# Two input layouts in one piece per partition, and another order of a kernel's first instructions

## The chip, the core and the metric

The kernel runs on one core of one Trainium2 chip. The metric is the device time of one execution in microseconds (us). Engines are named as in the profile: PE is TensorE (matmuls; PEld its weight loads), DVE is VectorE, ACT is ScalarE, POOL is GpSimd, SP issues transfers; a "q" behind an engine's name is its instruction queue.

## What is computed

Two decoder layers on `x` (8 batches x 100 tokens x 512), float32:

```python
x = x + _L0_xattn_ref(_layernorm(x), ctx_512, Wq, Wkv_expand, Wout)   # 16 heads, causal
x = x + _L0_ffn_ref(_layernorm(x), Wg, W1, W2, W3)                    # 8 experts, top 2
x = x + _L1_xattn_ref(_layernorm(x), ctx_512, ...)                    # 361 keys, latent
x = x + _L1_ffn_ref(_layernorm(x), w_gate_up, w_down)                 # int8-like rounding

def _layernorm(x, axis=-1, eps=1e-05):
    m = jnp.mean(x, axis=axis, keepdims=True)
    v = jnp.var(x, axis=axis, keepdims=True)
    return (x - m) / jnp.sqrt(v + eps)
# in _L0_xattn_ref, latent_kv = ctx_512, of which the causal mask lets only the first 100 keys count
qp = q @ Wq.T
k, v = jnp.split(latent_kv @ Wkv_expand.T, 2, axis=-1)
```

Only the start of the first layer's attention is touched by the change.

## The kernel before

Each engine has its own instruction list, written out by hand, and semaphores join them. B = 8 batches, T = 100 tokens, D = 512, KC = 4 chunks of 128. The tokens lie on partitions: `X` is 100 x 8 x 512.

Float32 products are made of three fast matmuls (`mm3`, L148 to L150): each operand is split into a rounded part "hi" and the remainder "lo", and hi*hi, hi*lo and lo*hi are added up in PSUM. ACT makes hi with a cast, DVE makes lo with a subtraction.

The start, up to the first attention scores:

- SP (L605 to L616, then `load_plain`, L618) issues, on one queue and in this order: x in two halves of four batches, the 128x128 identity, the mask, the turned context (`ctx_t`), and the weights Wkv (512 KB), Wq and Wout (1 MB each); then the table `route` (100 rows of 2.4 KB), `wg`, and 256 KB blocks of `w_gate_up` in rows of 2 KB on 128 partitions, whose maxima DVE takes later (`dve_maxima`, L1937).
- DVE takes the statistics of each batch (L72) when the half with it has landed, then the moments (L77), variance plus epsilon (`veps`, L79), ACT takes the square root (`ln_act`, L86), DVE the reciprocal (L81).
- Per batch b: DVE normalises (`normalise`, L128) into one of two buffers, PE turns it (`ln_transposes`, L114) into PSUM bank 4 or 5, ACT casts it (`ln_high`, L119), DVE takes the remainder (`ln_low`, L124). The turning of batch b waits for `ln_low` of batch b-2.
- PE makes V of batch v = b-2 (L148 to L150, 128x512) behind the turning of batch b, and ACT copies it out (L1092). The first V waits for the lo parts of context and Wkv, `A["wlo"]` at 2; V of batch v waits for the copy of V of batch v-2.
- The weights' split: ACT's `act_split(k)` (L1077), DVE's `split(k)` (L1931); k is 0 context, 1 Wkv, 2 Wq, 3 Wout. Before, ACT runs split 0, split 1, the square root, split 2, and then the loop over batches; DVE runs both `normalise`, split 0, split 1, the loop, and then split 2, twelve maxima in two groups, the copy of K group 1 (L1849), split 3, the copy of K group 3 and so on. ACT runs split 3 behind the last V copy, then its copies of K groups 0, 2, 4 (L990).
- PE goes on with eight K groups (L148 to L150, 128x400); group 4 waits for ACT's copy of group 0, group 5 for DVE's copy of group 1.
- POOL waits for identity and mask, casts both, and fills `V` with ones (L819, 100x4224), then waits for `route` and `wg`.

Of the kernel before, what the change touches and what calls it, by code (L numbers as in the profile page):

```python
# [17 lines left out]
B, T, D = 8, 100, 512  # L18
KC = D // 128
LN_EPS = 1e-5  # L20
NH0, HD0, LAT = 16, 32, 128
# [28 lines left out]
NP1 = NH0 // 2  # L50
# [16 lines left out]
def layer_norm_steps(X, stats, mv, veps, std, rstd, s, ph):  # L67


    def batch(dve, n):  # L70

        dve.bn_stats(one(stats, n), one(X, n)).then_inc(s["stats"], 1)  # L72

    def vector(dve):
        dve.wait_ge(s["stats"], B * (ph + 1))
        for b in range(B):
            dve.bn_aggr(mv[:, b, :], stats[:, b, :]).then_inc(s["moments"], 1)  # L77
        dve.wait_ge(s["moments"], B * (ph + 1))
        dve.tensor_scalar(veps[:, :], mv[:, :, 1], LN_EPS, None, ALU.add).then_inc(s["var"], 1)  # L79
        dve.wait_ge(s["std"], ph + 1)  # L80
        dve.reciprocal(rstd[:, :], std[:, :]).then_inc(s["rstd"], 1)  # L81
        dve.wait_ge(s["rstd"], ph + 1)

    def scalar(act):
        act.wait_ge(s["var"], ph + 1)
        act.activation(std[:, :], veps[:, :], ACT.Sqrt).then_inc(s["std"], 1)  # L86

    return batch, vector, scalar
# [7 lines left out]
def build_kernel(nc, x, ctx_t, wq0_t, wkv0_t, wout0_t, ident_d, mask_d, wg_t, w12_d, w3_d, route_d,  # L96
                 ctxn_d, cos_d, sin_d, foldq_d, krt_d, foldp_d,
                 wup_d, wdown_d, wupt_d, wdownt_d, out):
    with ExitStack() as top:
# [3 lines left out]
        def sems(phase, names):  # L103
            return {n: sem(f"{phase}_{n}") for n in names.split()}
# [12 lines left out]
        def ln_high(act, ph, b, xh):  # L117
            act.wait_ge(LN["xnt"], B * ph + b + 1)
            act.copy(xh[:, :, b * T:(b + 1) * T], TP[b % 2]).then_inc(LN["hi"], 1)  # L119

        def ln_low(dve, ph, b, xh, xl):
            dve.wait_ge(LN["hi"], B * ph + b + 1)
            t = slice(b * T, (b + 1) * T)
            dve.tensor_tensor(xl[:, :, t], TP[b % 2], xh[:, :, t].bitcast(F32), ALU.subtract).then_inc(LN["lo"], 1)  # L124

        def normalise(dve, ph, b):
            wait(dve, LN["xnt"], B * ph + b - 1)
            dve.tensor_scalar(xn[:, b % 2, :], X[:, b, :], mv[:, b, 0:1], rstd[:, b:b + 1],  # L128
                              ALU.subtract, ALU.mult).then_inc(LN["xn"], 1)
# [3 lines left out]
        def wait(e, s, v):  # L133

            if isinstance(v, int):
                if v > 0:
                    e.wait_ge(s, v)
            elif v.min_val >= 0:
                e.wait_ge(s, v)
            else:  # L140
                count = e.alloc_register(f"count{next(numbers)}")
                e.reg_alu(count, v, 0, ALU.max)
                e.wait_ge(s, count)
                e.free_register(count)
# [9 lines left out]
        X = sb("X", [T, B, D])  # L154
# [27 lines left out]
        XH = sa("xnT_hi", [128, KC, NCX], F32R)  # L182
        XL = sa("xnT_lo", [128, KC, NCX], F32R)
        RAW_CTX, RAW_WKV, RAW_WQ, RAW_WO = 0, NCX, NCX + 2 * D, NCX + 2 * D + KC * D
        RAW_N = RAW_WO + KC * D
        raw0 = sa("raw0", [128, RAW_N])
        hi0 = sa("hi0", [128, RAW_N], F32R)
        lo0 = sa("lo0", [128, RAW_N], F32R)
        mask_f = sa("mask_f", [T, T])
        maskb = sa("maskb", [T, T], BF16)  # L190
# [169 lines left out]
        for b in range(B):  # L360
# [23 lines left out]
        A = sems("a", "x x2 consts wctx wwkv wwq wwo "  # L384
                      "cast whi wlo vones vps vsb qk qsb ksb sc mx_wgh sub_wgl exp_wuh pt ptsb_wul pv_xtl rs onorm ot oh ol op res")

        E = sems("e", "consts wghi_ex wglo_diff gate gating picked ranks route cast_pad xnst "
                      "w12 xs0 xs1 w30 w31 xtp xth gps ups silu h htp ht yps yb ys0 ys1 x")
# [6 lines left out]
        FOLDQ = [C["fq0"]] * 3 + [A["wctx"], A["wwkv"], A["wwq"], A["wwo"], E["consts"]]  # L395
        XS, W3S = [E["xs0"], E["xs1"]], [E["w30"], E["w31"]]

        def part(t, at, *dims):
            n = int(np.prod(dims))
            v = t[:, at:at + n]  # L400
            if len(dims) == 2:
                return v.rearrange("p (a b) -> p a b", a=dims[0])
            return v

        def turned_round(a):

            return (a + KC * D) % RAW_N
# [10 lines left out]
        ln_batch, ln_vec, ln_act = layer_norm_steps(X, stats, mv, veps, std, rstd, LN, 0)  # L418
        lnf_batch, lnf_vec, lnf_act = layer_norm_steps(X, stats, mv, veps, std, rstd, LN, 3)
        lnc_batch, _, _ = layer_norm_steps(X, stats, mv, veps, std, rstd, LN, 2)  # L420

        def lnc_moments(dve, h):
# [179 lines left out]

        @block.sync
        def _(sp):
            xr = x.rearrange("b t d -> t b d")  # L605
            sp.dma_start(X[:, 0:B // 2, :], xr[:, 0:B // 2, :]).then_inc(A["x"], 16)
            sp.dma_start(X[:, B // 2:B, :], xr[:, B // 2:B, :]).then_inc(A["x2"], 16)
            sp.dma_start(ident[:, :], ident_d).then_inc(A["consts"], 16)
            sp.dma_start(mask_f[:, :], mask_d).then_inc(A["consts"], 16)
            sp.dma_start(part(raw0, RAW_CTX, B, T), ctx_t[:, :, 0:T]).then_inc(A["wctx"], 16)  # L610
            sp.dma_start(part(raw0, RAW_WKV, 2 * D), wkv0_t).then_inc(A["wwkv"], 16)
            sp.dma_start(part(raw0, RAW_WQ, KC * D), wq0_t).then_inc(A["wwq"], 16)
            sp.dma_start(part(raw0, RAW_WO, KC * D), wout0_t).then_inc(A["wwo"], 16)

            sp.dma_start(route[:, :], route_d).then_inc(E["consts"], 16)
            sp.dma_start(wg[0][:, :, :], wg_t).then_inc(E["consts"], 16)  # L616
# [196 lines left out]

        @block.gpsimd
        def _(pool):
            pool.wait_ge(A["consts"], 32)
            pool.tensor_copy(identb[:, :], ident[:, :]).then_inc(A["cast"], 1)
            pool.tensor_copy(maskb[:, :], mask_f[:, :]).then_inc(A["cast"], 1)
            pool.memset(V[:, :, :, :], 1.0).then_inc(A["vones"], 1)  # L819
            pool.memset(mgc[:, 0:1], MAGIC).then_inc(A["vones"], 1)  # L820
            pool.memset(mgc[:, 1:2], -MAGIC).then_inc(A["vones"], 1)

            pool.wait_ge(E["consts"], 32)
            pool.tensor_copy(trib[:, :], route[:, RT_TRI:RT_TRI + T]).then_inc(E["cast_pad"], 1)
            pool.memset(onesb[:, :], 1.0).then_inc(E["cast_pad"], 1)
            pool.wait_ge(W["scst"], 48)
            for n in range(B + 1):
# [6 lines left out]
                for buf, inv in zip(parts(n, TURNED_AT[n]), scales):  # L834
                    c, w = buf.shape[1], buf.shape[2]
# [237 lines left out]
        def _(act):  # L1073
            def act_split(k):
                a, z, name = SPLITS[k]
                act.wait_ge(A[name], 16)
                act.copy(part(hi0, turned_round(a), z - a), raw0[:, a:z]).then_inc(A["whi"], 1)  # L1077

            act_split(0)
            act_split(1)  # L1080
            ln_act(act)
            act_split(2)
            for b in range(B + 2):
                if b < B:
                    ln_high(act, 0, b, XH)
                if b < 2:
                    continue
                if b == 2:
                    act.wait_ge(A["vones"], 1)
                v = b - 2  # L1090
                act.wait_ge(A["vps"], v + 1)
                act.copy(V[:, v, :, 0:HD0], PS[0:T, v % 2, :].rearrange("p (h d) -> p h d", h=NH0)).then_inc(A["vsb"], 1)  # L1092
# [40 lines left out]
            act_add(B - 2)  # L1133

            lne_act(act)
            act.wait_ge(E["consts"], 32)
            act.copy(wg[1][:, :, :], wg[0][:, :, :]).then_inc(E["wghi_ex"], 1)
            def act_logits(h, gates):
                act.wait_ge(E["gate"], gates)
# [256 lines left out]
        def pe_fold_m(pe, i, j):  # L1396

            if i < 3:
                pe.wait_ge(C["fq0"], 48)
            else:  # L1400
                pe.wait_ge(FOLDQ[i], 32 if i < NP1 - 1 else 48)
            wait(pe, C["msb"], i - 1)
            for h in range(2):
                for c in range(LK):
                    last = pe.matmul(PS[:, j, h * R1:(h + 1) * R1], FQR[i][:, h, c * DK:(c + 1) * DK],  # L1405
                                     FQR[i][:, h, CQ + c * R1:CQ + (c + 1) * R1], start=(c == 0), stop=(c == LK - 1))
            last.then_inc(C["m"], 1)
# [101 lines left out]

        @block.tensor  # L1510
        def _(pe):
            pe.wait_ge(A["consts"], 32)
            for b in range(B + 2):
                if b < B:
                    ln_transposes(pe, 0, b)
# [47 lines left out]
            for b in range(B + 1):  # L1563
# [6 lines left out]
                if b > 0:  # L1570
# [3 lines left out]
                    t = slice((b - 1) % 2 * T, ((b - 1) % 2 + 1) * T)  # L1574
# [181 lines left out]
        def dve_gating(dve):  # L1756
# [10 lines left out]
            dve.wait_ge(g, 16)  # L1767
            dve.tensor_copy(top2i[:, :, :], top8i[:, :, 0:TOPK]).then_inc(g, 1)
            dve.wait_ge(g, 17)
            dve.wait_ge(E["consts"], 32)  # L1770
            for i in range(TOPK):
                dve.tensor_tensor(onehot[:, i, :, :], route[:, None, RT_IOTA:RT_IOTA + NE].broadcast_to((T, B, NE)),
                                  top2i[:, :, i, None].broadcast_to((T, B, NE)), ALU.is_equal).then_inc(g, 1)
# [147 lines left out]
        def _(dve):  # L1921
# [6 lines left out]
            def split(k):  # L1928
                a, z, _ = SPLITS[k]
                dve.wait_ge(A["whi"], k + 1)  # L1930
                dve.tensor_tensor(lo0[:, a:z], raw0[:, a:z], part(hi0, turned_round(a), z - a).bitcast(F32), ALU.subtract).then_inc(A["wlo"], 1)  # L1931
# [18 lines left out]

            normalise(dve, 0, 0)
            normalise(dve, 0, 1)
            split(0)
            split(1)
            for b in range(B):
                ln_low(dve, 0, b, XH, XL)
                if b + 2 < B:
                    normalise(dve, 0, b + 2)
            split(2)
            dve_maxima(0)  # L1960
            dve_maxima(1)
# [45 lines left out]
            for b in range(B):  # L2007
                t = slice(b % 2 * T, (b % 2 + 1) * T)
# [299 lines left out]
```

## Time and profile before

| | |
|---|---|
| median of 3 runs | 794.08 us |
| lowest and highest | 793.75, 795.1 us |
| profiled execution, first to last instruction | 794.2 us |
| busy in it: PE, DVE, ACT, POOL | 681.5, 511.8, 416.1, 251.1 us |
| mean granted clock of PE | 0.937 |
| transfers over the span | 119.00 MB, mean 150 GB/s |

The profiled execution's time is read from its first to its last instruction; nothing else of it is on record, and it lies 0.1 us from the median. Start times in all views count from the first instruction. A row's busy time is time in which the engine executed, also where that execution was stretched by something else.

### The profile page before, as it was taken

The numbers are of one execution on the slowest core, as the hardware profiler recorded it, in microseconds if no ns is written. First come the engines' busy times: TensorE is split into PE (matmuls) and PEld (weight loads), VectorE is DVE, ScalarE is ACT, GpSimd is POOL, SyncE is SP. The second block draws the span as 40 slices with busy tenths as digits, with TensorE's granted clock in tenths as the row PEclk, the third lists the DMA queues.
The fourth block names the chain that finished last, engine by engine and source line by source line (L and its number), as shares of the span: only waits on it lengthen the run. The fifth ranks groups of instructions, "written<-read, shape, count | busy, mean of one in ns | idle before, by whom it ended". The sixth has DMA issues, their size and how long they took to land.

```text
span 794.2 us, 12017 instructions
## 1 busy us (share of the span) xinstructions
PE 681.5 (86%) x4229; PEld 546.6 (69%) x4235; DVE 511.8 (64%) x1041; ACT 416.1 (52%) x779; POOL 251.1 (32%) x278
## 2 busy tenths in 40 slices
PE   0799999762899999998798999999999799799975
PEld 0587777552777777778696878988888377566542
DVE  4886677476466665633867777457776545777676
ACT  2614566454456556522327778458786532455453
POOL 2000652133132232107305748218374001122233
PEclk9988899865899999999589999999999999999999
DMA  8563951499557656679410132322368982111000
GB/s 261 197 232 112 328 151 57 132 395 339 194 185 244 177 169 185 173 243 270 128 31 1 52 93 62 73 52 52 90 180 214 352 286 74 54 53 41 14 14 30
DMA packets 82973, 119.00 MB, mean 150 GB/s; under 512 B 40770, under 2 KB 63038, under 8 KB 79330
## 3 DMA queue, kind: packets, MB, share of 16 engines
q1 hardware_dynamic: 79777, 109.71, 43.1%
q0 software_dynamic: 3136, 8.53, 4.5%
q8 instruction: 34, 0.56, 0.3%
q14 instruction: 26, 0.20, 0.1%
HBM read 97.15 MB, written 27.62 MB: 157 GB/s over the span
## 4 chain that ended last, share of the span: by engine, by line
PE 56%; issue 15%; DVE 12%; ACT 7%; POOL 4%; DMA 3%; ACTq 1%; SPq 0%; DVEq 0%; POOLq 0%
PE PS L148 11%; PE PS L150 10%; PE PS L149 10%; PE PS L1314 4%; PE PS L1491 3%; PE PS L1676 3%; PE PS L1375 3%; POOL wraw L910 3%; PE PS L1416 2%; ACT w_hi L963 2%; DMA raw<-wkv_in 2%; PE PS L1405 2%; PE PS L1467 1%; PE PS L1699 1%; PE PS L1358 1%
## 5 line engine op out<-in xcount | busy, mean ns | idle before, releaser
L910 POOL TENSOR_TENSOR wraw<-wraw,rinv 128x361 f32<-128x361 f32 (+1 forms) x104 | 80.4, 785 | 105.5 <-DVE rinv L1895 104.8
L1738 DVE TENSOR_TENSOR w_lo<-w,w_hi 128x1408 fp32r<-128x1408 f32 x40 | 64.8, 1620 | 38.4 <-ACT w_hi L963 38.4
L1052 ACT ACTIVATE wraw<-PS,nmx 128x361 f32<-128x361 f32 (+1 forms) x104 | 58.5, 564 | 23.6 <-DVE nmx L1902 20.9
L1902 DVE TENSOR_REDUCE nmx<-PS 128x1 f32<-128x361 f32 (+1 forms) x104 | 54.5, 527 | 22.6 <-PE PS L150 22.2
L861 POOL DMA_INDIRECT xb<-xn_scratch,rows x20 | 36.4, 1820 | 102.6 <-PE PS L1286 99.5
L938 POOL TENSOR_TENSOR wraw<-gs,us 128x352 f32<-128x352 f32 (+1 forms) x28 | 26.7, 955 | 131.9 <-ACT gs L1229 103.5
L1905 DVE TENSOR_TENSOR pt_lo<-PS,pt_hi 128x384 fp32r<-128x384 f32 (+1 forms) x104 | 55.3, 531 | 14.3 <-ACT pt_hi L1058 13.4
L963 ACT CAST w_hi<-w 128x1408 fp32r x40 | 54.7, 1369 | 18.1 <-issue 9.6
L148 PE MATMUL PS<-w_hi,xt_hi 128*128 128x352 f32 x160 | 57.3, 358 | 6.1 <-DVE xt_lo L1732 6.0
L1491 PE MATMUL PS<-ident,wraw 128*128 128x128 f32 x312 | 51.9, 275 | 4.7 <-POOL wraw L910 2.8
L1314 PE MATMUL PS<-w,ht 128*128 128x512 f32 (+1 forms) x120 | 54.9, 593 | 0.7 <-DVE ht L1750 0.7
L1058 ACT CAST pt_hi<-PS 128x384 fp32r<-128x384 f32 (+1 forms) x104 | 48.5, 467 | 11.0 <-PE PS L1491 10.8
L150 PE MATMUL PS<-w_hi,xt_lo 128*128 128x352 f32 x160 | 52.6, 329 | 0.0
L149 PE MATMUL PS<-w_lo,xt_hi 128*128 128x352 f32 x160 | 52.5, 328 | 0.0
L148 PE MATMUL PS<-pf_hi,cx_hi 128*128 128x512 f32 (+1 forms) x112 | 47.1, 421 | 2.9 <-DVE cx_lo L2088 2.8
L1491 PEld LDWEIGHTS PS<-ident,wraw 128*128 128x128 f32 x312 | 38.8, 140 | 14.4 <-POOL wraw L910 6.9
L150 PE MATMUL PS<-pf_hi,cx_lo 128*128 128x512 f32 (+1 forms) x112 | 44.6, 398 | 0.0
L149 PE MATMUL PS<-pf_lo,cx_hi 128*128 128x512 f32 (+1 forms) x112 | 44.1, 394 | 0.0
L148 PEld LDWEIGHTS PS<-w_hi,xt_hi 128*128 128x128 f32 x160 | 31.1, 194 | 19.0 <-DVE xt_lo L1732 18.7
L148 PE MATMUL PS<-pt_hi,kn_hi 128*128 128x384 f32 (+1 forms) x96 | 36.3, 378 | 7.8 <-issue 4.5
L839 POOL TENSOR_TENSOR raw_even<-raw_even,wraw 128x384 f32<-128x384 f32 (+1 forms) x14 | 14.2, 1041 | 90.6 <-DMA inv_down<-sc_scratch 61.8
L148 PE MATMUL PS<-kt_hi,q_hi 128*128 128x362 f32 (+1 forms) x104 | 41.5, 399 | 0.5 <-ACT wraw L1052 0.5
(275 smaller groups left out, 1867.4 us busy)
## 6 DMA issues: line engine op xcount, KB each, us to landing
w<-w_in SPq DMA_DIRECT2D x20, 768.0 KB, 5.7
w<-w_in SPq DMA_DIRECT2D x8, 1408.0 KB, 12.1
fq_raw<-foldq_in SPq DMA_DIRECT2D x6, 1088.0 KB, 7.7
cx_raw<-tile_scratch SPq DMA_DIRECT2D x6, 1024.0 KB, 5.0
ys_scratch<-yb SPq DMA_DIRECT2D x20, 256.0 KB
ctx_scratch<-ctxo SPq DMA_DIRECT2D x24, 192.0 KB, 1.9
fp_raw<-foldp_in SPq DMA_DIRECT2D x6, 640.0 KB, 5.8
wraw<-wup_in SPq DMA_DIRECT2D x12, 256.0 KB, 4.0
```

The costliest lines, as they stand in the source:

```text
L148: pe.matmul(o, lh, rh, start=start, stop=False)
L149: pe.matmul(o, lh, rl, start=False, stop=False)
L150: return pe.matmul(o, ll, rh, start=False, stop=stop)
L910: pool.tensor_tensor(P1[slot][0:rows, 0:NK], P1[slot][0:rows, 0:NK], rinv[0:rows, jj, t:t + 1].broadcast_to((rows, NK)), ALU.mult).then_in ...
L963: act.copy(WH[which][:, :], w12_of(act_whi.e, which)).then_inc(WHS[which], 1)
L1052: act.activation(P1[weights_slot(m, t)][r, 0:NK], PS[r, scores_bank(m, t), 0:NK], ACT.Exp, bias=nmx[r, jj, t:t + 1], accum_out=rsum[r, jj, ...
L1058: act.copy(pt_place(PTH, t), turned(m, t)).then_inc(C["pth"], 1)
L1314: last = pe.matmul(PS[:, 4 + i % 2, :], HT[i % 2][0:rows, c * 128:(c + 1) * 128], W3R[i % 2][0:rows, c * D:(c + 1) * D], start=(c == 0), s ...
L1491: last = pe.transpose(PS[:, turned_bank(m, t), c * 128:(c + 1) * 128], P1[weights_slot(m, t)][:, c * 128:(c + 1) * 128], ident[:, :])
L1738: dve.tensor_tensor(WL[which][:, :], w12_of(dve_wlo.e, which), WH[which][:, :].bitcast(F32), ALU.subtract) \
L1902: dve.tensor_reduce(nmx[r, jj, t:t + 1], PS[r, scores_bank(m, t), 0:NK], AX.X, ALU.max, negate=True).then_inc(C["max"], 1)
L1905: dve.tensor_tensor(pt_place(PTL, t), turned(m, t), pt_place(PTH, t).bitcast(F32), ALU.subtract) \
```

## The change

x and the turned context are laid out in memory so that each partition reads one contiguous piece: x as token, batch, column (8 KB per token and half, where it was four pieces of 2 KB), the context cut to 100 columns per batch and flattened (3,200 bytes per partition, where it was eight pieces of 400 bytes). The mask's load goes behind Wout's; POOL and PE no longer wait for it at the start. On ACT the square root and the casts of batches 0 and 1 go ahead of the splits of context and Wkv, and Wq's goes into the loop at batch 4. On DVE the splits of context and Wkv go behind the second batch of the loop.

```diff
-            xr = x.rearrange("b t d -> t b d")
-            sp.dma_start(X[:, 0:B // 2, :], xr[:, 0:B // 2, :]).then_inc(A["x"], 16)
-            sp.dma_start(X[:, B // 2:B, :], xr[:, B // 2:B, :]).then_inc(A["x2"], 16)
+            sp.dma_start(X[:, 0:B // 2, :], x[:, 0:B // 2, :]).then_inc(A["x"], 16)
+            sp.dma_start(X[:, B // 2:B, :], x[:, B // 2:B, :]).then_inc(A["x2"], 16)
             sp.dma_start(ident[:, :], ident_d).then_inc(A["consts"], 16)
-            sp.dma_start(mask_f[:, :], mask_d).then_inc(A["consts"], 16)
-            sp.dma_start(part(raw0, RAW_CTX, B, T), ctx_t[:, :, 0:T]).then_inc(A["wctx"], 16)
+            sp.dma_start(part(raw0, RAW_CTX, B * T), ctx_t).then_inc(A["wctx"], 16)
...
             sp.dma_start(part(raw0, RAW_WO, KC * D), wout0_t).then_inc(A["wwo"], 16)
+            sp.dma_start(mask_f[:, :], mask_d).then_inc(E["consts"], 16)
...
         def _(pool):
-            pool.wait_ge(A["consts"], 32)
+            pool.wait_ge(A["consts"], 16)
             pool.tensor_copy(identb[:, :], ident[:, :]).then_inc(A["cast"], 1)
-            pool.tensor_copy(maskb[:, :], mask_f[:, :]).then_inc(A["cast"], 1)
             pool.memset(V[:, :, :, :], 1.0).then_inc(A["vones"], 1)
...
-            pool.wait_ge(E["consts"], 32)
+            pool.wait_ge(E["consts"], 48)
+            pool.tensor_copy(maskb[:, :], mask_f[:, :]).then_inc(A["cast"], 1)
...
+            ln_act(act)
+            ln_high(act, 0, 0, XH)
+            ln_high(act, 0, 1, XH)
             act_split(0)
             act_split(1)
-            ln_act(act)
-            act_split(2)
-            for b in range(B + 2):
+            for b in range(2, B + 2):
                 if b < B:
                     ln_high(act, 0, b, XH)
-                if b < 2:
-                    continue
+                if b == 4:
+                    act_split(2)
...
             normalise(dve, 0, 0)
             normalise(dve, 0, 1)
-            split(0)
-            split(1)
             for b in range(B):
                 ln_low(dve, 0, b, XH, XL)
                 if b + 2 < B:
                     normalise(dve, 0, b + 2)
+                if b == 1:
+                    split(0)
+                    split(1)
             split(2)
...
-        x_in=w["x"],
-        ctx_t_in=ctx.transpose(2, 0, 1),
+        x_in=w["x"].transpose(1, 0, 2),
+        ctx_t_in=ctx[:, :T].transpose(2, 0, 1).reshape(LAT, B * T),
```

The other waits on `E["consts"]` rise by the mask's 16 (on ACT, DVE and, for the fold of W, PE), and PE's first wait on `A["consts"]` falls to 16.

## Rows read from the trace of the kernel before

**Rows 1.** The page: its head, and the chain that ended last, by engine.

```profile
span 794.2 us, 12017 instructions
PE 56%; issue 15%; DVE 12%; ACT 7%; POOL 4%; DMA 3%; ACTq 1%; SPq 0%; DVEq 0%; POOLq 0%
```

**Rows 2.** The chain of waits, 0 to 75 us: start, us, what.

```profile
3.30 12.85 DMA raw<-wkv_in
16.17 1.04 ACT hi L1077
17.24 1.28 ACT L86
...
32.98 2.20 DVE lo L1931
```

**Rows 3.** The timeline, 0 to 19 us: transfers' issues, POOL, the first norm.

```profile
0.74 1.28 ACT L1077 ACT_TABLE_LOAD   x1 [0.74 <-PEq L2301]
...
3.30 4.98 SPq L611 DMA_DIRECT2D raw<-wkv_in  x1
8.17 2.47 DVE L72 BATCH_NORM_STATS2 stats<-X 100x6 f32<-100x512 f32 x4 [8.17 <-DMA X<-x_in]
...
13.21 2.47 DVE L72 BATCH_NORM_STATS2 stats<-X 100x6 f32<-100x512 f32 x4 [2.56 <-DMA X<-x_in]
13.69 0.29 POOL L817 CAST identb<-ident 128x128 bf16<-128x128 f32 x1 [13.24 <-DMA mask_f<-mask_in]
...
14.13 3.62 POOL L819 MEMSET V<- 100x4224 f32 x1
14.89 0.86 ACT L1077 CAST hi<-raw 128x800 fp32r<-128x800 f32 x1 [12.87 <-DMA raw<-ctx_t_in]
...
16.39 1.45 DVE L79 TENSOR_SCALAR veps<-mv 100x8 f32<-100x8 f32 x1
...
18.53 0.21 ACT L86 ACTIVATE std<-veps 100x8 f32<-100x8 f32 x1
```

**Rows 4.** `veps` over the whole trace: ns least, median, most.

```profile
L79 DVE TENSOR_SCALAR veps<-mv x2: 172/812/1451, 16.4 to 159.0; 100x8 f32<-100x8 f32 x2
```

**Rows 5.** Stretches: PE, PEld, DVE, ACT, POOL busy; granted clock; transfers' share; GB/s.

```profile
6.00:8.00 2.00, 0.00 (x0) 0.00 (x0) 0.00 (x0) 0.00 (x0) 0.00 (x0) 1.00 1.02 225
...
16.00:18.00 2.00, 0.00 (x0) 0.00 (x0) 1.81 (x7) 1.81 (x2) 1.82 (x3) 1.00 1.02 402
...
20.00:22.00 2.00, 1.27 (x8) 0.96 (x6) 2.00 (x4) 1.57 (x3) 0.00 (x0) 1.00 1.07 251
...
26.00:28.00 2.00, 2.00 (x8) 1.46 (x8) 1.03 (x2) 1.13 (x3) 0.00 (x0) 1.00 1.02 405
```

**Rows 6.** The timeline, 18 to 35 us: norm, splits, V.

```profile
18.68 1.90 ACT L1077 CAST hi<-raw 128x2048 fp32r<-128x2048 f32 x1
...
19.01 1.00 DVE L128 TENSOR_SCALAR xn<-X,mv,rstd 100x512 f32<-100x512 f32 x2
...
19.93 2.12 DVE L1931 TENSOR_TENSOR lo<-raw,hi 128x800 fp32r<-128x800 f32 x2
...
21.30 0.49 ACT L119 CAST xnT_hi<-PS 128x400 fp32r<-128x400 f32 x1 [0.17 <-PE PS L114]
...
23.60 0.29 PEld L148 LDWEIGHTS PS<-hi 128*100 128x100 f32 x1
...
27.24 0.59 ACT L1092 COPY V<-PS 100x512 f32<-100x512 f32 x1 [0.79 <-PE PS L150]
...
27.91 0.49 ACT L119 CAST xnT_hi<-PS 128x400 fp32r<-128x400 f32 x1
...
32.90 2.28 DVE L1931 TENSOR_TENSOR lo<-raw,hi 128x2048 fp32r<-128x2048 f32 x1
```

**Rows 7.** The timeline, 35 to 41 us: DVE and PE behind the loop.

```profile
35.10 4.58 DVE L1937 TENSOR_REDUCE wscale<-wraw 128x1 f32<-128x512 f32 x6
...
40.21 0.70 PE L148 MATMUL PS<-hi 128*128 128x400 f32 x1 [2.38 <-DVE raw L1849]
```

More of the change, by code:

```diff
@@ L1135, in _ @@
             lne_act(act)
-            act.wait_ge(E["consts"], 32)
+            act.wait_ge(E["consts"], 48)
             act.copy(wg[1][:, :, :], wg[0][:, :, :]).then_inc(E["wghi_ex"], 1)
@@ L1400, in pe_fold_m @@
             else:
-                pe.wait_ge(FOLDQ[i], 32 if i < NP1 - 1 else 48)
+                pe.wait_ge(FOLDQ[i], 32 if i < NP1 - 1 else 64)
             wait(pe, C["msb"], i - 1)
@@ L1511, in _ @@
         def _(pe):
-            pe.wait_ge(A["consts"], 32)
+            pe.wait_ge(A["consts"], 16)
             for b in range(B + 2):
@@ L1769, in dve_gating @@
             dve.wait_ge(g, 17)
-            dve.wait_ge(E["consts"], 32)
+            dve.wait_ge(E["consts"], 48)
             for i in range(TOPK):
```

## The prediction

> **What bounds the kernel now.** I read first the page's head and its chain by engine [rows 1]: the kernel is one long chain, mostly over PE, so a delay at the start can reach the end undiminished unless a wait for something else swallows it. The change touches only the first 40 us, so the other views are of that stretch. The chain of waits there [rows 2] starts at a transfer: Wkv lands at 16.15 us, ACT casts it for 1.04 us, loads the table for the square root for 1.28 us, and through the rest of the norm the chain comes to DVE, and at 32.98 to DVE's split of Wq. The timeline shows what stands next to that transfer [rows 3]: the second half of x lands at 13.21, its statistics take 2.47, and `veps` runs from 16.39 for 1.45 us, ending 0.09 us behind POOL's fill of V (14.13 + 3.62 = 17.75). So three things end almost together before the square root: fill, table load and Wkv's cast. Then comes the loop over batches [rows 6] and a stretch in which PE waits for DVE [rows 7]: PE resumes at 40.21, when DVE has done Wq's split, twelve maxima and one copy.
>
> I call the start of the first `normalise` T; before it is 19.01 [rows 6]. Two questions decide: how much earlier is T, and how much longer does it take from T to PE's resumption, 40.21 - 19.01 = 21.2 us?
>
> **When T comes: the transfer of x.** A half (100 x 4 x 512 x 4 bytes = 819 KB) takes 13.21 - 8.17 = 5.04 us, 163 GB/s [rows 3]. The change makes pieces of 8 KB out of pieces of 2 KB. Is the piece what is slow? The stretches say hardly [rows 5]: 405 GB/s are reached at 26 to 28 us, where rows of 2 KB go to 128 partitions, and 402 at 16 to 18 us with the 8 KB rows of Wq and Wout. The rate is low, 225 GB/s, while x moves to 100 partitions, and falls to 251 again at 20 to 22 us, about where `route` with its contiguous 2.4 KB rows on 100 partitions has its turn (my reading from the order of issue; the view doesn't name the transfer). What the slow stretches share is 100 partitions, which stays. So I take little from the piece: 0.25 us a half, x complete at 13.21 - 0.5 = 12.7.
>
> Bounds: if x moved at the 402 GB/s of rows 5, a half would take 2.04 us and x be there 6.0 us earlier. On the other side the context's 1024 pieces become 128, and the SP queue, which stood 4.98 us at Wkv's issue until the first half had landed [rows 3], may stand no longer; then Wkv, Wq and Wout move beside x. If of 225 GB/s they took a third, x (1.64 MB) would get 150 and need 10.9 us, some 1.0 us more than the 10.1 of two halves before.
>
> A rule to weigh: the Trainium skill's page "DMA: Bandwidth & Descriptors", section "Why a DMA increments its semaphore by 16 and not by 1", says that a transfer is spread over as many engines as the largest number up to 16 that divides the outermost dimensions, so 100 partitions use 10 engines. By that rule the engine count stays at 10 through the change, and with 402/16 = 25 GB/s for each a half would take 3.3 us and x be there 3.5 us earlier; the 5.04 us of the trace are well above that, so something besides the count slows x.
>
> **From x to T.** Behind x DVE needs 2.47 + 0.7 (statistics, moments) and would reach `veps` at about 15.9. `veps` takes 172 ns undisturbed and 1451 ns here [rows 4], so it waited for POOL's fill. That cover stays: POOL waits for the identity, which is queued right behind x, and no longer for the mask: I put POOL's start at 13.3 for x as before, 12.8 with x 0.5 earlier (13.69 with the mask [rows 3]). One cast less in front of it: the fill starts 0.23 later at 13.0, ends at 16.65, `veps` at 16.75. The table load is now ACT's first work at the start, where one of 1.28 us already stands at 0.74 us [rows 3], and since the casts behind the square root need none before either, it costs nothing. From `veps` to T there are square root 0.21, reciprocal and handovers, 19.01 - 18.53 + 0.04 = 0.52. T = 17.3, a gain of 1.7 us (1.2 with x as before). The fill, not the table load or Wkv's cast, is what is late next.
>
> A rule of the Trainium skill stands behind this ("SBUF — State Buffer", section "Who interferes with whom"): a VectorE operation such as tensor_scalar in a two-port mode and a GpSimd operation exclude each other for a whole instruction. The trace agrees, with 1451 against 172 ns. Were the page wrong here, `veps` would end at about 16.1 and T be some 0.7 us earlier.
>
> **From T to PE's resumption.** Before, both engines did the splits of context and Wkv, and ACT that of Wq, while they waited for x or for T's transposes: the casts at 14.89, 16.17 and 18.68 [rows 2, 3, 6]. Those covers go.
> - ACT casts batches 0 and 1 until T + 2.8 (21.30 + 0.49 - 19.01 [rows 6]), then context 0.86 and Wkv 1.04 [rows 2, 3], until T + 4.7.
> - DVE does `ln_low` and `normalise` twice until T + 4.1 (four times about 0.5), then both splits, 2.12 [rows 6], until T + 6.2.
> - PE's first V thus starts at T + 6.2, where it started at 23.60 = T + 4.6: 1.5 us later, as the turning of batch 2 is done meanwhile. PE waits here with nothing else to do.
> - The loop goes on at PE's pace with that delay. ACT casts batch 4, before at 27.91 = T + 8.9, from T + 10.4 to T + 10.9. Then comes Wq's split, 1.90: T + 12.8. Behind it stand three V copies at 0.6 and three casts at 0.5 (0.59 and 0.49 with handovers [rows 6]) until batch 7's cast is done: T + 16.1. PE waits for the copy of V 2 before V 4, and for batch 5's remainder before turning batch 7, so it can't run ahead. DVE's last `ln_low` (0.5) ends at T + 16.6.
> - DVE's split of Wq started at 32.90 = T + 13.9, and would start at T + 16.5: **2.6 us more** between T and everything behind. I keep 1.5 as the lower bound (only PE's delay, if Wq's cast hides) and 3.0 as the upper.
>
> Behind this nothing changes order: 2.28, 4.58 of maxima [rows 6, 7], a copy, PE. Their data was there before DVE came. ACT's split of Wout and copies also move by about 2.5, so PE's pause before K group 5, 2.38 us [rows 7], stays, and its clock falls and returns as before. The mask's cast and the later waits for `route`, `wg` and mask lie far ahead of the first scores near 55 us, so they cost nothing; if `wg` were late they would cost only from there.
>
> **Sum.** -1.7 + 2.6 = +0.9 us on a profiled span of 794.2, so 795.1; the span is 0.1 over the median of the runs, which gives 794.08 + 0.9 = 795.0 us.
>
> **Rivals.** What a measurement of this kernel tells from no change is about 0.2%, 1.6 us.
> - *x hardly faster, splits in the way* (the forecast), chance 0.50: 795.0, own range 794.2 to 796.0.
> - *Pieces were the limit*: x 3.5 us or so earlier. For it: nothing else in the rows moves pieces of 2 KB from places 200 KB apart, as x does; against it, 225 GB/s with whatever else was under way. -3.5 - 1.2 + 2.6 = -2.1: 792.0 us. It ends on the faster side once x gains over 1.4 us, measurably over 3.0. Chance 0.20.
> - *A new collision*: the later loads move beside x, x 1.0 us later: +1.0 - 1.2 + 2.6 = +2.4, 796.5 us. For it the 4.98 us that the queue stood; against it that Wkv already moved beside the second half. Chance 0.14.
> - *The splits stay hidden*: Wq's cast finds a gap and only PE's 1.5 us remain: -1.7 + 1.5 = -0.2, 793.9 us. Chance 0.16. Against it: ACT, behind batch 4, has 1.1 us of work per batch, which is PE's whole pace at its higher level.
>
> **How the numbers follow.** Range: 791.7 (the second case with some spread, not its extreme of -6.0 - 1.2 + 2.6 = -4.6) to 796.9. Faster by over 0.2%: most of the second case and little of the others, 0.20. Slower by over 0.2%: most of the third and the tail of the first, 0.24. Within: 0.56.
>
> **What would show it.** Right: statistics of the second half start near 12.7; POOL's fill still ends 0.1 before `veps`; no table load before the square root; V's first product at T + 6; Wq's split on DVE at T + 16.5; PE resumes near 41.1. Wrong: x lands before 11 or after 14; `veps` is short; DVE's split of Wq starts less than T + 15.5; or the shift at 41 us isn't found again at 100 and at 700 us.

## The result, and the profile after

| | before | after |
|---|---|---|
| median | 795.66 us (22 runs) | 799.2 us (22 runs) |
| lowest to highest | 791.99 to 801.89 | 796.11 to 805.13 |
| profiled execution: own time, span | -, 794.2 us | 796.47, 794.7 us |

The ratio is 1.0048, 95% interval 1.003 to 1.0067: the change makes the kernel slower by some 3.8 us. The forecast was +0.9 us, 795.0, within 791.7 to 796.9. The three runs shown beforehand (794.08) lay 1.6 us under the median of 22, and a profiled execution's own time is 1.8 us more than its span, which the rows before didn't tell. 799.2 lies 2.3 us above the range, and 1.6 of that is this baseline. But the rise itself, 3.8 us (2.4 to 5.3 by the interval), is four times the 0.9 that I worked out. Both profiled spans are draws from runs that spread over 10 us; that they differ by 0.5 us says little, and the start has to be compared instant by instant.

The timeline of the changed kernel, 0 to 43 us (start, duration, engine, line, operation; it answers to rows 3, 6 and 7):

```profile
0.74 1.28 ACT L86 ACT_TABLE_LOAD   x1 [0.74 <-PEq L2302]
...
2.48 0.43 SPq L609 DMA_DIRECT2D raw<-wkv_in  x1
...
8.61 2.47 DVE L72 BATCH_NORM_STATS2 stats<-X 100x6 f32<-100x512 f32 x4 [8.61 <-DMA X<-x_in]
13.96 2.47 DVE L72 BATCH_NORM_STATS2 stats<-X 100x6 f32<-100x512 f32 x4 [2.88 <-DMA X<-x_in]
...
14.40 3.61 POOL L817 MEMSET V<- 100x4224 f32 x1
...
17.14 0.97 DVE L79 TENSOR_SCALAR veps<-mv 100x8 f32<-100x8 f32 x1
...
18.62 1.00 DVE L128 TENSOR_SCALAR xn<-X,mv,rstd 100x512 f32<-100x512 f32 x2
...
21.31 1.81 ACT L1076 CAST hi<-raw 128x800 fp32r<-128x800 f32 x2
...
22.66 2.12 DVE L1931 TENSOR_TENSOR lo<-raw,hi 128x800 fp32r<-128x800 f32 x2
...
24.83 0.75 PE L148 MATMUL PS<-hi 128*100 128x512 f32 x1 [2.04 <-DVE lo L1931]
...
29.48 1.91 ACT L1076 CAST hi<-raw 128x2048 fp32r<-128x2048 f32 x1
...
35.00 2.28 DVE L1931 TENSOR_TENSOR lo<-raw,hi 128x2048 fp32r<-128x2048 f32 x1
...
42.31 0.45 PE L148 MATMUL PS<-hi 128*128 128x400 f32 x1 [2.38 <-DVE raw L1849]
```

To be seen: SP no longer stands at Wkv's issue (0.43 us for 4.98 [rows 3]), yet the second half of x lands later, 13.96 for 13.21. `veps` ends at 18.11, 0.10 behind POOL's fill, and T is 18.62, only 0.4 us earlier. V starts at T + 6.2, DVE's split of Wq at T + 16.4, and PE resumes at T + 23.7. That is 2.1 us later than in [rows 7].

The chain of waits of the changed kernel (start, us, what) begins with x itself, where [rows 2] began with Wkv, and passes through Wq's cast in the loop:

```profile
1.24 12.70 DMA X<-x_in
13.96 2.48 DVE stats L72 x4
...
22.74 2.05 DVE lo L1931 x2
...
29.58 1.80 ACT hi L1076
31.38 0.48 ACT V L1092
31.87 0.41 ACT xnT_hi L119
32.30 0.57 DVE xnT_lo L124
```

### The profile page after: what moved, and what is told of

It reads as the page before. It is cut to its first block, busy times and chain, and to the rows that moved or that the text cites. A ratio compares the mean times of both kernels' runs of the same rounds, so it can differ in the third digit from the quotient of the medians.

```text
span 794.7 us, 12016 instructions
## 1 busy us (share of the span) xinstructions
PE 675.2 (85%) x4229; PEld 540.5 (68%) x4235; DVE 509.7 (64%) x1041; ACT 414.2 (52%) x778; POOL 249.5 (31%) x278
## 4 chain that ended last, share of the span: by engine, by line
PE 52%; issue 16%; DVE 14%; ACT 7%; DMA 5%; POOL 4%; ACTq 1%; SPq 0%; DVEq 0%; POOLq 0%
PE PS L148 11%; PE PS L150 10%; PE PS L149 10%; PE PS L1314 3%; PE PS L1375 3%; PE PS L1491 3%; PE PS L1676 3%; POOL wraw L909 3%; ACT w_hi L962 2%; DMA X<-x_in 2%; DMA yg<-ys_scratch,slots 1%; PE PS L1699 1%; PE PS L1358 1%; DVE X L2042 1%; DVE xt_lo L1732 1%
## 5 line engine op out<-in xcount | busy, mean ns | idle before, releaser
L1051 ACT ACTIVATE wraw<-PS,nmx 128x361 f32<-128x361 f32 (+1 forms) x104 | 58.6, 564 | 23.6 <-DVE nmx L1902 21.1
L860 POOL DMA_INDIRECT xb<-xn_scratch,rows x20 | 34.5, 1725 | 104.6 <-PE PS L1286 101.5
L1905 DVE TENSOR_TENSOR pt_lo<-PS,pt_hi 128x384 fp32r<-128x384 f32 (+1 forms) x104 | 55.2, 531 | 14.3 <-ACT pt_hi L1057 13.4
L838 POOL TENSOR_TENSOR raw_even<-raw_even,wraw 128x384 f32<-128x384 f32 (+1 forms) x14 | 14.6, 1071 | 93.0 <-DMA inv_down<-sc_scratch 63.3
```

The costliest lines, as they stand in the source:

```text
L1051: act.activation(P1[weights_slot(m, t)][r, 0:NK], PS[r, scores_bank(m, t), 0:NK], ACT.Exp, bias=nmx[r, jj, t:t + 1], accum_out=rsum[r, jj, ...
L1905: dve.tensor_tensor(pt_place(PTL, t), turned(m, t), pt_place(PTH, t).bitcast(F32), ALU.subtract) \
```

## The experiments

Instants are of one profiled execution each. The table gathers them: x is the second half's landing (the start of its statistics), T the first `normalise`, R PE's resumption at K group 5, S PE's turning of the weights' scales (`turn_scales`, L1539 in the kernel before), an instant near 70 us that all kernels share. Ratios are to the kernel before, with 95% intervals; where a kernel ran once, its time stands instead, and one time says little, since runs of one kernel spread over 10 us.

| kernel | x | T | R | R - T | S | ratio |
|---|---|---|---|---|---|---|
| before | 13.21 | 19.01 | 40.21 | 21.2 | 70.76 | |
| before, again | 12.61 | 18.54 | 38.73 | 20.2 | 70.12 | 0.9985 (0.9961 to 1.0008) |
| after | 13.96 | 18.62 | 42.31 | 23.7 | 73.76 | 1.0048 (1.003 to 1.0067) |
| after, again | 14.05 | 18.74 | 42.42 | 23.7 | 73.71 | 1.0049 (1.0027 to 1.0072) |
| order only | 13.40 | 18.59 | 42.27 | 23.7 | 73.45 | 1.0055 (1.0035 to 1.0075) |
| transfers only | 14.02 | 19.07 | 39.52 | 20.5 | 71.10 | 0.9989 (0.9964 to 1.0014) |
| later loads held | 13.11 | 17.80 | 41.30 | 23.5 | 72.17 | once, 800.84 us |
| x in 2 KB pieces | 14.17 | 18.87 | 42.55 | 23.7 | 74.15 | once, 799.25 us |
| fill first | 13.61 | 17.47 | 41.04 | 23.6 | 72.06 | once, 801.04 us |
| Wq ahead of the loop | 13.68 | 18.40 | 40.29 | 21.9 | 71.75 | once, 797.94 us |
| DVE's old order | 13.59 | 18.28 | 38.90 | 20.6 | 70.67 | 0.9984 (0.9964 to 1.0004) |
| x in 96 + 4 | 11.88 | 16.56 | 40.24 | 23.7 | 71.53 | 1.0024 (1.0001 to 1.0047) |
| x on 128 | 8.4 or before | 13.09 | 36.77 | 23.7 | 68.04 | 0.9973 (0.9942 to 1.0004) |
| all that helps | 8.5 or before | 12.34 | 32.42 | 20.1 | 63.77 | 0.9895 (0.9868 to 0.9923) |

**The order alone**: the kernel before with the change's hunks on ACT and DVE, old transfers.

> The old transfers with the new order on ACT and DVE. Theory (the splits stand in the way): x's second half lands at 13.2 us as before, POOL's fill ends at 17.75 and holds veps until then, the table load is gone from the path, so the first normalise starts at T = 18.4; the first V starts at T + 6.2, DVE's split of Wq at T + 16.4, PE resumes at K group 5 at T + 23.7 = 42.1 us, 1.9 us later than before, and the time rises by 2 us or more. Rival (the order is free, the transfers cost): PE resumes at 39.6 to 40.2 us, the time is unchanged or 0.6 us less.

```profile
42.27 0.45 PE L148 MATMUL PS<-hi 128*128 128x400 f32 x1 [2.38 <-DVE raw L1850]
```

R = 42.27 and a ratio of 1.0055: a loss as large as the whole change's is there with the old transfers.

**The transfers alone**: the changed kernel with ACT's and DVE's hunks taken back.

> The new layouts and the mask behind Wout, with the old order on ACT and DVE. Theory (the later loads move beside x): the second half lands at 13.9 to 14.0 us as in the changed kernel, though its pieces are larger; the splits hide again, T is 18.6 to 19.3, PE resumes 21.2 us behind T, at 39.8 to 40.5, and the time stays within 1 us of before. Rival (the order costs nothing): PE resumes at 42.3 us as in the changed kernel and the time rises by as much as there.

```profile
39.52 0.45 PE L148 MATMUL PS<-hi 128*128 128x400 f32 x1 [2.47 <-DVE raw L1848]
```

x at 14.02, T = 19.07, and the ratio's interval (0.9964 to 1.0014) has 1 in it: no gain from the layouts and the mask's place is seen, and x lands late here too. R - T is 20.5, less than the 21.2 of [rows 6, 7], which brings up the question of what the old loop takes on average.

**Later loads held back.**

```diff
+            sp.wait_ge(A["x2"], 16)
             sp.dma_start(part(raw0, RAW_WKV, 2 * D), wkv0_t).then_inc(A["wwkv"], 16)
```

> The changed kernel, with SP waiting for x's second half before it issues Wkv and all loads behind it. Theory (the later loads move beside x): with nothing but identity and context beside it, the second half lands at 12.7 to 13.2 us where it landed at 13.96, and T and PE's resumption come about 0.8 us earlier. Rival (the pieces of 8 KB are themselves no faster or slower on 100 partitions): it lands at 13.9 again. If it lands before 10 us, the piece was the limit and the collision hid a large gain.

```profile
13.11 2.47 DVE L72 BATCH_NORM_STATS2 stats<-X 100x6 f32<-100x512 f32 x4 [2.49 <-DMA X<-x_in]
```

x lands at 13.11, 0.85 us before the changed kernel's. The same kernel's landings differ by up to 0.6 us between two traces (13.21 and 12.61), but the time between the two halves tells the groups apart: 4.97 to 5.13 us in the four traces in which SP stood or was held before Wkv, 5.35 to 5.87 in the seven with x on 100 partitions and Wkv, Wq and Wout issued from 2.5 us on. Held, halves of 8 KB pieces are 4.97 us apart (8.14 to 13.11); halves of 2 KB pieces are 5.04 apart in [rows 3]. The piece's size is worth next to nothing.

**Which pieces freed the queue**: the changed kernel with x's old layout.

> The changed kernel with x in its old layout, pieces of 2 KB, the context in the new one. Which pieces freed the queue? If x's 800 pieces do, Wkv's issue stands for microseconds again until the first half lands, and the second half lands at 12.6 to 13.4 us. If the context's 1024 pieces did, Wkv is issued at 2.5 us without a stop, and x lands at 13.9 to 14.5 us with small pieces too, since the later loads move beside it.

```profile
2.57 0.43 SPq L610 DMA_DIRECT2D raw<-wkv_in  x1
...
4.43 2.24 SPq L615 DMA_DIRECT2D route<-route_in  x1
...
14.17 2.47 DVE L72 BATCH_NORM_STATS2 stats<-X 100x6 f32<-100x512 f32 x4 [3.39 <-DMA X<-x_in]
```

With the 800 small pieces of x still there SP doesn't stop at Wkv; its first longer stop is one of 2.24 us at `route`. So it was the cut of the context from 1024 pieces to 128 that freed the queue, and x lost by it. Whether the context's pieces alone would shut it, or only on top of x's 800, is not shown: 1024 pieces behind x in large pieces weren't run.

**POOL's fill first**, the changed kernel with

```diff
         def _(pool):
+            pool.memset(V[:, :, :, :], 1.0).then_inc(A["vones"], 1)
             pool.wait_ge(A["consts"], 16)
```

> The changed kernel with POOL's fill of V ahead of its wait for the identity. Theory (POOL's fill holds veps back): veps takes 0.17 us instead of 0.97, T comes 0.8 us earlier against x's landing, at x + 3.9 instead of x + 4.66, and PE resumes 0.8 us earlier. Rival (veps is slow for another reason, its first use or the queue): veps takes 1 us again.

```profile
0.74 3.62 POOL L815 MEMSET V<- 100x4224 f32 x1 [0.29 <-POOLq L2302]
...
13.61 2.47 DVE L72 BATCH_NORM_STATS2 stats<-X 100x6 f32<-100x512 f32 x4 [2.93 <-DMA X<-x_in]
16.79 0.17 DVE L79 TENSOR_SCALAR veps<-mv 100x8 f32<-100x8 f32 x1
```

`veps` takes 0.17 us, T is 3.86 behind x instead of 4.66. The fill held it. PE resumes 1.3 us earlier than in the changed kernel, of which 0.35 is x's own earlier landing. The one time taken, 801.04 us, shows no gain.

**Wq's split ahead of the loop**, the changed kernel with

```diff
             act_split(1)
+            act_split(2)
             for b in range(2, B + 2):
...
-                if b == 4:
-                    act_split(2)
```

> The changed kernel with ACT's split of Wq put behind that of Wkv, ahead of the loop, instead of into batch 4. Theory (two costs in the order: PE's first V 1.5 us later behind DVE's splits, and Wq's cast of 1.9 us in ACT's way): V still starts at T + 6.2, but DVE's split of Wq starts at about T + 15.3 instead of T + 16.4 and PE resumes at T + 22.5 instead of T + 23.7. Rival (Wq's cast hides in batch 4): PE resumes at T + 23.7 or later.

```profile
32.98 2.28 DVE L1930 TENSOR_TENSOR lo<-raw,hi 128x2048 fp32r<-128x2048 f32 x1
```

R - T falls from 23.7 to 21.9, further than the 22.5 expected: Wq's cast costs 1.8 us in batch 4, not 1.2. V still starts at T + 6.2 (24.61), and DVE's split of Wq at T + 14.6.

**DVE's splits ahead of the loop again**: the changed transfers, ACT in the order square root, splits 0 and 1, casts 0 and 1, split 2, loop; DVE as before.

> The changed kernel's transfers and its square root ahead of the splits, with DVE's old order, and on ACT both splits ahead of the first cast and Wq's behind the second. Theory (only the places of the splits cost): T = 18.6 as in the changed kernel, PE resumes 20.1 to 21.2 us behind it, at 38.7 to 39.9, and the time is 0.1 to 0.3% under the kernel before. Rival (what costs lies in the transfers or behind 42 us): the time is above the kernel before again.

R - T is 20.6 and the time is that of before or just under it. So of the 3.1 us (23.7 - 20.6), Wq's place took 1.8, and the places of the splits of context and Wkv (behind the first casts on ACT, behind batch 1 on DVE) took 1.3.

**Both kernels again, unchanged.**

> The kernel before, once more and unchanged: how much a measurement moves by itself. Theory (what the trace of before shows between 60 and 105 us, 10 us of low clock, was a lucky draw): the ratio is within 0.25% of 1, and this trace has another 3 to 10 us of low clock there, and is later by 1 to 4 us at 105 us with the same instructions. Rival: the same 10 us of low clock again, so that what the changed kernel lost behind 42 us belongs to the change.

> The changed kernel, once more and unchanged. If the 2.1 us by which PE resumes later at 42 us are all that the change costs, the ratio is 1.0026 on average; if there is a further cost of 1.7 us behind it, 1.0048 again. The trace shows the same instants up to 42 us within 0.3 us (x at 13.9, T 18.6, PE 42.3), and other stretches of low clock behind it.

Stretches of 42 to 60 and 60 to 105 us, each kernel twice (PE, PEld, DVE, ACT, POOL busy; then granted clock; share and GB/s of transfers). Before, again:

```profile
42.00:60.00 18.00, 17.17 (x110) 16.33 (x110) 14.52 (x24) 2.63 (x4) 0.00 (x0) 0.87 0.60 212
60.00:105.00 45.00, 41.37 (x385) 35.18 (x384) 28.20 (x64) 21.31 (x41) 19.55 (x18) 0.85 0.66 220
```

The kernel before, first trace:

```profile
42.00:60.00 18.00, 16.74 (x108) 15.38 (x108) 15.36 (x26) 2.49 (x5) 0.00 (x0) 0.89 0.65 239
60.00:105.00 45.00, 41.37 (x401) 35.07 (x399) 29.62 (x68) 22.84 (x41) 19.07 (x18) 0.89 0.66 221
```

After, and after again:

```profile
60.00:105.00 45.00, 41.37 (x347) 35.67 (x346) 29.92 (x68) 21.17 (x39) 16.49 (x16) 0.85 0.59 198
```

```profile
60.00:105.00 45.00, 42.22 (x330) 37.03 (x329) 28.16 (x65) 18.61 (x36) 16.66 (x16) 0.77 0.58 194
```

Each execution has its own granted clock behind 60 us: 0.89 and 0.85 before, 0.85 and 0.77 after. Times behind 70 us in a single trace can't be laid to the change. The instants ahead of it repeat: the changed kernel's R within 0.1 us, the old one's within 1.5. The changed kernel's ratio came again at 1.0049, not at the 1.0026 of a cost of 2.1 us; but those 2.1 us were counted from the first trace's R of 40.21, which is late: against the mean of both traces of before, 39.47, R is 2.9 us later. All executions of four sessions together have means of 796.3 us before (79 runs, standard error 0.24) and 799.8 after (28 runs, 0.43), 3.6 us apart (error 0.5); S stands 3.3 us apart (70.44 against 73.74, means of two traces each). The start thus accounts for the measured rise within its error, and no further cost is needed. I haven't shown that there is none.

**x in 96 and 4 partitions**, the changed kernel with

```diff
-            sp.dma_start(X[:, 0:B // 2, :], x[:, 0:B // 2, :]).then_inc(A["x"], 16)
+            sp.dma_start(X[0:96, half, :], x[0:96, half, :]).then_inc(landed, 16)
+            sp.dma_start(X[96:T, half, :], x[96:T, half, :]).then_inc(landed, 16)
```

> The changed kernel, each half of x loaded as two transfers, of 96 and of 4 partitions. Theory (a transfer to 100 partitions is what is slow, at 163 GB/s): 96 partitions reach 300 to 400 GB/s as the weights do, the second half lands at 8 to 10 us, PE resumes 4 to 5 us earlier than the changed kernel's 42.3, and the time falls by 4 us against the changed kernel, to about that of before or 1 to 3 us under it. Rival (x is slow for another reason, its place in memory or the start of the queue): it lands at 13 to 14 us again.

**x on 128 partitions**, the changed kernel with

```diff
-        X = sb("X", [T, B, D])
+        X128 = sb("X", [128, B, D])
+        X = X128[0:T, :, :]
...
-            sp.dma_start(X[:, 0:B // 2, :], x[:, 0:B // 2, :]).then_inc(A["x"], 16)
+            sp.dma_start(X128[:, 0:B // 2, :], x[:, 0:B // 2, :]).then_inc(A["x"], 16)
...
-        x_in=w["x"].transpose(1, 0, 2),
+        x_in=np.pad(w["x"].transpose(1, 0, 2), ((0, 128 - T), (0, 0), (0, 0))),
```

> The changed kernel with x padded to 128 rows in memory and loaded to 128 partitions (28 in 100 more bytes). Theory (a transfer to 100 or 96 partitions is what is slow, whatever its pieces): a half moves at some 400 GB/s as the weights do, 2.6 us for 1.05 MB, the second half lands at 8.5 to 9 us, POOL's fill follows it and T is about 13.4, PE resumes at T + 23.7 = 37 us, and the time falls by 5 us against the changed kernel. Rival (x is slow because it is first in the queue, or by its place in memory): it lands at 14 us or later, as there are more bytes, and nothing is won.

Stretches with 96 + 4 partitions:

```profile
4.00:6.00 2.00, 0.00 (x0) 0.00 (x0) 0.00 (x0) 0.00 (x0) 0.00 (x0) 1.00 1.22 225
6.00:8.00 2.00, 0.00 (x0) 0.00 (x0) 0.32 (x1) 0.00 (x0) 0.00 (x0) 1.00 0.78 164
```

Stretches and timeline with 128, behind one stretch of the changed kernel:

```profile
4.00:6.00 2.00, 0.00 (x0) 0.00 (x0) 0.00 (x0) 0.00 (x0) 0.00 (x0) 1.00 0.96 235
```

```profile
4.00:6.00 2.00, 0.00 (x0) 0.00 (x0) 0.10 (x1) 0.00 (x0) 0.00 (x0) 1.00 1.00 418
6.00:8.00 2.00, 0.00 (x0) 0.00 (x0) 2.00 (x4) 0.00 (x0) 0.00 (x0) 1.00 0.98 396
```

```profile
5.89 4.98 DVE L72 BATCH_NORM_STATS2 stats<-X 100x6 f32<-100x512 f32 x8 [5.89 <-DMA X<-x_in]
8.87 3.61 POOL L818 MEMSET V<- 100x4224 f32 x1
```

More bytes land far sooner: 418 GB/s for 235, the first half at 5.89 for 8.61, and the second before DVE has done with the first, as the eight statistics run without a pause. PE resumes at 36.77, as expected, and the time falls by 0.76% against the changed kernel. With 96 + 4 partitions the second half lands at 11.88, between the two theories, and PE resumes 2.1 us earlier where 4 to 5 were expected; the rates stay at 225 and 164 GB/s. So the slow case isn't one of 100 alone. The small transfers to 4 partitions ran beside those to 96, and 96 by themselves weren't tried.

**All that helps**: the kernel of DVE's old order with x on 128 partitions and POOL's fill first.

> x on 128 partitions, the new context layout and mask place, POOL's fill of V ahead of its wait, DVE's old order, and on ACT: square root, splits 0 and 1, casts of batches 0 and 1, split of Wq, loop. Theory: the second half at 8.7, statistics and moments 3.2, veps 0.2 since no fill stands in its way, T = 12.6; all splits lie in pauses again, so PE resumes at T + 21.2 = 33.8 us, 6.4 us before the kernel before, and the time falls by about 6 us (0.8%). Rival (the splits' data become late: context, Wkv and Wq): T as said, but PE resumes only at 35 to 37 us, and the time falls by 3 to 5 us.

```profile
5.95 5.00 DVE L72 BATCH_NORM_STATS2 stats<-X 100x6 f32<-100x512 f32 x8 [5.95 <-DMA X<-x_in]
11.66 0.17 DVE L79 TENSOR_SCALAR veps<-mv 100x8 f32<-100x8 f32 x1
...
12.34 1.00 DVE L128 TENSOR_SCALAR xn<-X,mv,rstd 100x512 f32<-100x512 f32 x2
...
25.11 2.28 DVE L1931 TENSOR_TENSOR lo<-raw,hi 128x2048 fp32r<-128x2048 f32 x1
...
32.42 0.45 PE L148 MATMUL PS<-hi 128*128 128x400 f32 x1 [2.52 <-DVE raw L1849]
```

T = 12.34 and R = 32.42; the ratio 0.9895 is some 8.4 us of 797.0, the median of before beside it (6.2 to 10.5 by the interval), where 6 were expected; S comes 6.7 us earlier. It beats both kernels. The chain ahead of T is now DVE's own: statistics, 5.0 us without a pause.

## Why the prediction was wrong

Its time and range were missed by two terms of its sum. The change of x's landing, put at -0.5 us, came out at +0.75; and the loop's extra time, put at +2.6, at +3.0 to +3.2. The loss itself is the order's, as forecast: it is there with the old transfers. What the third rival ("a new collision", 796.5, chance 0.14) named, x landing later beside the freed loads, came too, and ate what the rest of the way to T had gained.

- *x's transfer: wrong.* The step took 0.5 us off for larger pieces and landed x at 12.7; measured are 13.96 and 14.05. The reading that pieces hardly matter was right, and that of 100 partitions as the slow case was right as far as that 128 are fast (the runs with loads held back and with 128 partitions show it). What failed is the choice between the bounds: the freed queue, named as the upper bound (+1.0; its own figures, 10.9 - 10.1, make 0.8), was the rule. With later loads beside it x landed at 13.6 to 14.2 in seven traces, and at 12.6 to 13.4 in the four with the queue shut or held. My argument against it was that Wkv moved beside the second half anyway. So did Wq and Wout, which SP issued at 8.33 and 8.80 us, and the second half was hardly slower for it: 5.04 us behind the first, 4.97 with nothing beside. Issued from 2.5 us on, the same loads put 5.35 us or more between the halves, and the first half lands at 8.2 to 8.6 where it landed at 7.5 to 8.3. Why the early issue costs more isn't shown. The term is +0.75 in place of -0.5, and +1.1 in the means of two traces each.
- *From x to T: right.* The fill was what held `veps`; from x to T I counted 4.6 us and 4.66 came. The table load stands at 0.74 us.
- *From T to PE's resumption: right in its instants, mis-sized in its difference.* V at T + 6.2, Wq's split at T + 16.5, were found at T + 6.2 and T + 16.4; 21.2 + 2.6 = 23.8 came out as 23.7. But the 21.2 was one draw. The old loop goes at PE's pace, and PE gets faster on the way: three V products of the first trace begin with one of 0.73 us, two in the repetition, and then come 0.46 and 0.45. The granted clock reads 1.00 over all of it in both.

```profile
27.57 0.73 PE L148 MATMUL PS<-hi 128*100 128x512 f32 x1
29.30 0.46 PE L148 MATMUL PS<-hi 128*100 128x512 f32 x1
```

In the repetition:

```profile
25.15 0.73 PE L148 MATMUL PS<-hi 128*100 128x512 f32 x1
26.60 0.45 PE L148 MATMUL PS<-hi 128*100 128x512 f32 x1
```

From T to R the old order took 21.2 in the first trace, 20.2 in the repetition, 20.5 with transfers only; with DVE's old order it was 20.6, in the fastest kernel 20.1. With the change the chain of waits runs over ACT's cast of Wq, and R - T is 23.5 to 23.7 in all eight traces with its order on both engines. Against a mean of 20.5 for these five the term is +3.2, against the two traces of before alone +3.0, not +2.6. Within it both parts were mis-sized: the first V's delay of 1.5 us came to 1.3 at the end of the loop, Wq's cast, put at 1.1, to 1.8.
- *Sum.* T is 0.1 us earlier in the mean of two traces each (18.68 against 18.78), and the loop's term is 3.2: the start costs about 3.1, and measured are 3.3 at S and 3.6 in the pooled means. The forecast was +0.9. Of the 2.2 us between, x took 1.3 (14.0 for 12.7), the old loop's size 0.6, T's baseline 0.2 (the other trace of before has it 0.47 us earlier), and the way from x to T 0.1.
- *"Its clock falls and returns as before": not as such.* Between R and S the first trace of before took 30.5 us, its repetition 31.4 and the changed kernel 31.4 and 31.3. The first trace has the shortest way from R to S of all fourteen; the others take 30.9 to 31.8. In it the granted clock falls to 0.50 while PE still waits for R (0.83 over 38 to 40 us, 0.50 from 40 on), in the changed kernel only behind R (1.00 up to 42, 0.50 from 44 on). That goes with the shorter way, as less of PE's work falls into the slow stretch; it wasn't tested by itself.
- *The median beforehand*, of three runs, lay 1.6 us below that of 22, a larger offset than the predicted effect.

Two places of the Trainium skill bear on how x moves; first what the rows show. With the later loads held back, Wkv isn't issued before 13.1 us, so behind the first half little but x's second is left to move. The busy share of the 16 engines is then 0.61 and 0.58:

```profile
8.00:10.00 2.00, 0.00 (x0) 0.00 (x0) 1.86 (x4) 0.00 (x0) 0.00 (x0) 1.00 0.61 214
10.00:12.00 2.00, 0.00 (x0) 0.00 (x0) 0.61 (x2) 0.00 (x0) 0.00 (x0) 1.00 0.58 153
```

The spread over engines by a common divisor, which the prediction weighed ("DMA: Bandwidth & Descriptors", "Why a DMA increments its semaphore by 16 and not by 1"), gives 100 partitions 10 engines of 16, and the trace agrees with that count. It isn't all that slows x: 214 and 153 GB/s over ten engines are 21 and 15 GB/s each, for 25 in [rows 5], and the changed kernel has all 16 busy from 8 to 10 us (1.04) and still moves 231 GB/s. The rule gives 96 partitions all 16 engines, and there too the rates stayed low, with 4.2 us between the halves (7.68 to 11.88), so the count alone doesn't set the rate. "SBUF — State Buffer", section "Door 1: The DMA port swizzle (why `[64,N]` ≈ `[32,N]`)", has a partition's port chosen by bits of its number. If engines walk through consecutive rows, they may meet at one port. That is my guess for the low rates on 96 and 100 partitions beside the full one on 128; no run here separates ports from engines, and the cause stays open.

## What to carry to other kernels

Work that stands in a pause is free where it stands; moved behind the event that ends the pause, it is paid: here 1.8 us for the 1.9 of Wq's cast, and 1.3 us for the splits of context and Wkv. A queue that is choked by many small pieces may be protecting the transfer at its head, so ask what moves when it is unchoked. Before pieces are enlarged, compare rates by the number of partitions; and before one trace's stage length is used as a baseline, ask which engine sets it: the old loop, which went at PE's pace, varied by 1.1 us between traces, the changed one, set by ACT's casts, by 0.2.

## What the runs showed of the hardware

- While x moved in rows of 8 KB, all transfers together reached 418 GB/s with x on 128 partitions (4 to 6 us), 235 on 100 (4 to 6 us), 225 and 164 on 96 + 4 (4 to 8 us). With 28% more bytes the first half landed at 5.89 for 8.61 us, the second by 8.4 for 13.96.
- With the later loads held back and x's second half under way to 100 partitions, the busy share of the 16 DMA engines was 0.61 and 0.58.
- A fill by POOL stretched a DVE operation of 0.17 us to 0.97 and 1.45 us; it ended 0.1 us behind the fill. With the fill moved away it took 0.17.
- SP stood 4.98 us at Wkv's issue behind 800 pieces of x and 1024 of the context, and 0.43 behind 800 and 128. With the loads issued early, x landed about 0.8 us later.
- PE's granted clock differs between executions of the same kernel: 0.89 and 0.85, and 0.85 and 0.77, over 60 to 105 us. A V product's first part fell from 0.73 to 0.45 us one batch earlier in one execution than in another, with a granted clock of 1.00 in both.
